# Attention's table of centred rows and means: the residual on TensorE, squares and copies on ScalarE

**Profile.** The page is one execution under the profiler, slowest core; times in us unless marked ns, Lnnn a source line. Parts: engine busy times, 40 slices in busy tenths (PEclk is TensorE's granted clock), DMA queues, the critical chain, the costliest instruction groups (busy, mean ns, idle before and its releaser), DMA issues. The chain is left out here.

```text
span 2839.4 us, 53985 instructions
## 1 busy us (share of the span) xinstructions
PE 2232.1 (79%) x19601; PEld 1926.0 (68%) x19601; DVE 2382.5 (84%) x5888; ACT 917.6 (32%) x1685; POOL 1867.0 (66%) x1876
## 2 busy tenths in 40 slices
PE   0566767119999999999999999999999999998000
PEld 0355555118888888888888888888888888887000
DVE  9899999977888888888888888888888888887476
ACT  0355555132322323322232323222222322232254
POOL 6543331047777777777777777777777777777574
PEclk9957766559999999999999999999999999999555
DMA  2211110111222222222222222222222222221343
GB/s 77 71 27 25 28 24 17 33 59 43 65 51 54 62 55 53 58 59 53 53 64 51 54 58 58 51 54 59 58 51 54 61 55 54 58 59 36 110 120 94
DMA packets 185642, 158.36 MB, mean 56 GB/s; under 512 B 87184, under 2 KB 164416, under 8 KB 184032
## 3 DMA queue, kind: packets, MB, share of 16 engines
q1 hardware_dynamic: 109600, 115.42, 13.5%
q0 software_dynamic: 58464, 35.81, 8.5%
q10 hardware_dynamic: 17392, 4.35, 0.7%
HBM read 99.57 MB, written 55.87 MB: 55 GB/s over the span
## 5 line engine op out<-in xcount | busy, mean ns | idle before, releaser
L698 POOL DMA_INDIRECT key_b<-node_table,src_i x1568 | 1538.2, 981 | 478.1 <-issue 478.1
L815 PE MATMUL ps_sort<-piece,work 128*128 128x256 bf16 x12288 | 1408.0, 273 | 14.9 <-DVE work L1241 14.9
L815 PEld LDWEIGHTS ps_sort<-piece,work 128*128 128x128 bf16 x12288 | 1190.7, 98 | 190.9 <-issue 57.8
L981 ACT ACTIVATE ex<-expo 128x136 f32<-128x136 f32 x128 | 40.5, 316 | 1242.9 <-DVE expo L1320 1242.9
L1340 DVE TENSOR_TENSOR shared<-iota,shared 128x1024 bf16<-128x1024 bf16 x512 | 319.6, 682 | 0.0
L676 POOL DMA_INDIRECT shared<-vocabulary_rows,ids x128 | 152.9, 1194 | 236.6 <-DVE X L1155 185.1
L815 PE MATMUL ps_att<-piece,work 128*128 128x256 bf16 x2304 | 267.0, 273 | 0.0
L1241 DVE TENSOR_SCALAR work<-near_code 128x640 bf16<-128x640 bf16 (+1 forms) x1024 | 255.3, 321 | 0.0
L1258 DVE TENSOR_TENSOR shared<-ps_sort,low_mask 128x512 f32<-128x512 f32 x256 | 165.0, 686 | 101.3 <-PE ps_att L815 77.6
L815 PEld LDWEIGHTS ps_att<-piece,work 128*128 128x128 bf16 x2304 | 224.0, 98 | 25.5
L1094 DVE TENSOR_TENSOR key_b<-key_a 128x1024 f32<-128x1024 f32 (+1 forms) x176 | 197.6, 1168 | 1.5
(11 more groups left out here) (259 smaller groups left out, 2565.9 us busy)
## 6 DMA issues: line engine op xcount, KB each, us to landing
spare<-row_codes SPq DMA_DIRECT2D x96, 320.0 KB
slot_rows<-orow SPq DMA_DIRECT2D x128, 204.0 KB, 2.0
key_b<-node_table,src_i POOLq DMA_INDIRECT x1568
expert_rows<-y_out SPq DMA_DIRECT2D x64, 256.0 KB
big<-expert_rows SPq DMA_DIRECT2D x8, 2048.0 KB, 7.9
spare<-row_codes SPq DMA_DIRECT2D x32, 256.0 KB
vocabulary_rows<-big SPq DMA_DIRECT2D x4, 1088.0 KB
result<-shared ACTq DMA_DIRECT2D x8, 512.0 KB, 9.7
```

Source lines behind the costliest of these rows:

```text
L698: pool.indirect_dma_start(grow[:, i % GROW, c, :], None, table, bass.IndirectOffsetOnAxis(ap=gidx[:, i * CH + c:i * CH + c + 1], axis=0)). ...
L815: m = pe.matmul(ps_own[s][:, c, :] if c < 4 else ps_fifth[s], onehot[:, s, l, c * P:(c + 1) * P], piece[:, k, l, :, :].rearrange("p f l -> ...
```

**Timings so far.**

| what | value |
|---|---|
| time, median of 3 | 2844.52 us |
| profiled execution, its own time | 2841.15 us |
| its span | 2839.4 us |
| busy over the span: PE / DVE / ACT / POOL | 2232.1 / 2382.5 / 917.6 / 1867.0 us |
| 300 to 480 us (attention under the sort): PE / DVE / ACT busy | 125.83 / 172.93 / 100.98 us of 180 |
| granted TensorE clock there | 0.69 |
| last exchange of the sort ends | about 587 us |

**Reference program.**

```python
def reference(x, tok_W, q_weight, W_gat, ..., edge_index):          # x (64, 256) token numbers below 4360
    h = where(x != 0, take(tok_W.T, x), 0)                          # (64, 256, 64)
    n = layernorm(h)                                                # over the 64, no gain or offset
    att = sigmoid((n @ q_weight) @ n^T)                             # 256 x 256 within each of the 64 sequences
    h = h + att @ n
    return h + ffn(layernorm(h).reshape(16, 1024, 64), ...)         # h: 16384 tokens x 64

def ffn(x, W_gat, att_src, att_dst, b_gat, ln_gamma, ln_beta, W1, b1, W2, b2, edge_index):
    M = 16384
    h = (x.reshape(M, 64) @ W_gat).reshape(M, 4, 4)                 # heads x experts
    loops = arange(M)
    src, dst = concat([edge_index[0], loops]), concat([edge_index[1], loops])      # 262144 + 16384 edges
    a_src, a_dst = (h * att_src).sum(-1), (h * att_dst).sum(-1)
    e = leaky_relu(a_src[src] + a_dst[dst], 0.2)
    ee = exp(e - segment_max(e, dst)[dst])
    alpha = ee / (segment_sum(ee, dst)[dst] + 1e-16)
    agg = segment_sum(h[src] * alpha[:, :, None], dst).reshape(M, 16) + b_gat
    scores = layernorm(agg, ln_gamma, ln_beta).reshape(M, 4, 4).mean(1)
    topk_s, topk_i = top_k(scores, 2); w = softmax(topk_s)
    out = 0
    for ei in range(4):
        g = where(topk_i == ei, w, 0).sum(-1)
        out += g * (gelu(x @ W1[ei] + b1[ei]) @ W2[ei] + b2[ei])
    return out
```

**Patch.** The vocabulary table now holds, per entry, the row's mean and centred row (65 floats) and the normalised row (64). VectorE sums the rows and the squares of the vocabulary (GpSimd did, by halving sums), and ScalarE centres and scales them. In each pair TensorE adds the centred row to the attention value by a matmul with the identity; ScalarE squares the sum, copies it out of PSUM, adds the mean back for the residual kept in `X`, and scales the copy for the layer norm; VectorE only sums the squares and takes the reciprocal of the root. The parts of the pairs are spread over 20 units more of the plan. After the sort, the second rest is taken off behind the making of the codes and indices, and the third bf16 piece behind the copy of the codes. New semaphores and waits whose name alone changes are left out here, as is the memset of row 0.

```diff
-    vtab = [nc.dram_tensor(f"vocabulary_rows{n}", [VOCAB, 2 * D], F32, kind="Internal").ap() for n in range(2)]
+    VROW = 2 * D + 1
+    vtab = [nc.dram_tensor(f"vocabulary_rows{n}", [VOCAB, VROW], F32, kind="Internal").ap() for n in range(2)]
     self_keys = nc.dram_tensor("self_keys", [NTOK, 1], F32, kind="Internal").ap()
...
         xn2T = big
-        vrow = big[:, 0:(VB + 1) * 2 * D].rearrange("p (j f) -> p j f", f=2 * D)
+        vrow = big[:, 0:(VB + 1) * (VROW + 1)].rearrange("p (j f) -> p j f", f=VROW + 1)
+        v_mid, v_row = vrow[:, :, 1:1 + D], vrow[:, :, D + 2:VROW + 1]
         vsq = big[:, 4608:4608 + (VB + 1) * D].rearrange("p (j f) -> p j f", f=D)
-        vtree = big[:, 6912:6912 + (VB + 1) * D // 2].rearrange("p (j f) -> p j f", f=D // 2)
         y_ring = big[:, :].rearrange("p (s k f) -> p s k f", s=2, k=16)
...
         shared = sb("shared", [P, 8192])
-        erow = shared[:, 0:RING * 4 * 2 * D].rearrange("p (r t f) -> p r t f", r=RING, t=4)
-        erow_q = shared[:, 0:RING * 4 * 2 * D].rearrange("p (r s q d) -> p r s q d", r=RING, s=2, q=4)
-        xnT = shared[:, 2048:2304]
-        qT = shared[:, 2304:2816].rearrange("p (n s t) -> p n s t", n=2, s=2)
-        att = shared[:, 2816:3840].rearrange("p (m f) -> p m f", m=2)
-        xn2 = shared[:, 3840:4096].rearrange("p (t d) -> p t d", d=D)
+        erow = shared[:, 0:RING * 4 * VROW].rearrange("p (r t f) -> p r t f", r=RING, t=4)
+        erow_pair = shared[:, 0:RING * 4 * VROW].rearrange("p (r s f) -> p r s f", r=RING, s=2)
+        e_norm = erow_pair[:, :, :, D + 1:3 * D + 1]
+        e_mid = [erow_pair[:, :, s, at:at + D] for s in range(2) for at in (1, 3 * D + 1)]
+        e_mean = [erow_pair[:, :, s, at:at + 1] for s in range(2) for at in (0, 4 * D + 1)]
+        xnT = shared[:, 2064:2320]
+        qT = shared[:, 2320:2832].rearrange("p (n s t) -> p n s t", n=2, s=2)
+        att = shared[:, 2832:3856].rearrange("p (m f) -> p m f", m=2)
+        xn2 = shared[:, 3856:4112].rearrange("p (t d) -> p t d", d=D)
+        x_sq = shared[:, 4112:4368].rearrange("p (t d) -> p t d", d=D)
         hot = shared[:, 0:2 * HUNIT * P].bitcast(BF16).rearrange("p (s u n b) -> p s u n b", s=2, u=HUNIT, b=2)
...
                 plan.append((t - 0.1, "top turn", bit // 13 ^ 1))
-        plan.append((42.0, "vocabulary", 0))
+        plan += [(17.0, "vocabulary sum", 0), (33.0, "vocabulary squares", 0), (38.5, "vocabulary", 0)]
         BEAT0 = 75.0
-        BEAT = (t - 75.0 - BEAT0) / (PAIRS + 1)
+        BEAT = (t - 55.0 - BEAT0) / (PAIRS + 1)
         for b in range(-1, PAIRS + 1):
...
                                   ("normal", -1, 0.25), ("value", 0, 0.3), ("normalT", -1, 0.4), ("query", 1, 0.45),
-                                  ("normalC", -1, 0.47), ("queryT", 1, 0.55), ("sum", 0, 0.6), ("gat", -1, 0.62),
-                                  ("rows", -1, 0.7), ("root", 0, 0.75), ("scale", 0, 0.95)):
+                                  ("normalC", -1, 0.47), ("queryT", 1, 0.55), ("middle", 0, 0.6), ("gat", -1, 0.62), ("sum", 0, 0.64), ("squares", 0, 0.7),
+                                  ("rows", -1, 0.7), ("root", 0, 0.77), ("scale", 0, 0.95)):
                 if 0 <= b + lag < PAIRS:
...
             sp.dma_start(self_low[SELF0:P, :], self_keys.rearrange("(p t) o -> p (t o)", t=EB)).then_inc(self_back, 16)
-            sp.wait_ge(vocab_done, 1)
-            for n in range(2):
-                for m in range(2):
-                    half, to = slice(m * D, (m + 1) * D), slice((m ^ n) * D, ((m ^ n) + 1) * D)
-                    sp.dma_start(vtab[n][0:VB * P, to].rearrange("(p j) f -> p j f", j=VB), vrow[:, 0:VB, half]
+            for what, at in (("middle", (slice(0, D + 1), slice(D, VROW))), ("row", (slice(D + 1, VROW), slice(0, D)))):
+                if what == "middle":
+                    sp.wait_ge(vocab_centred, 1)
+                    sp.wait_ge(vocab_mean, 1)
+                    of = (slice(0, D + 1), slice(1, D + 2))
+                else:
+                    sp.wait_ge(vocab_done, 1)
+                    of = (slice(D + 2, VROW + 1), slice(D + 2, VROW + 1))
+                for n in range(2):
+                    sp.dma_start(vtab[n][0:VB * P, at[n]].rearrange("(p j) f -> p j f", j=VB), vrow[:, 0:VB, of[n]]
                                  ).then_inc(vocab_out, 16)
-                    sp.dma_start(vtab[n][VB * P:VOCAB, to], vrow[0:VREST, VB, half]).then_inc(vocab_out, 16)
+                    sp.dma_start(vtab[n][VB * P:VOCAB, at[n]], vrow[0:VREST, VB, of[n]]).then_inc(vocab_out, 16)
...
             zeroed = Chain(pool, vocab_chain)
-
-            def sum_rows(of, to):
-                zeroed.step(pool.tensor_tensor(vtree, of[:, :, 0:D // 2], of[:, :, D // 2:D], ALU.add))
-                for d in (16, 8, 4, 2):
-                    zeroed.step(pool.tensor_tensor(vtree[:, :, 0:d], vtree[:, :, 0:d], vtree[:, :, d:2 * d], ALU.add))
-                return pool.tensor_tensor(to, vtree[:, :, 0], vtree[:, :, 1], ALU.add)
-
-            pool.wait_ge(vocab_in, 16)
-            pool.wait_ge(vocab_rest, 16)
-            zeroed.step(pool.memset(vrow[0:1, 0, 0:D], 0.0))
-            zeroed.step(sum_rows(vrow[:, :, 0:D], vsum[:, 0, :]))
-            zeroed.step(pool.tensor_scalar(vsum[:, 1, :], vsum[:, 0, :], -1.0 / D, None, ALU.mult))
-            pool.tensor_tensor(vrow[:, :, D:2 * D], vrow[:, :, 0:D],
-                               vsum[:, 1, :].unsqueeze(2).broadcast_to([P, VB + 1, D]), ALU.add).then_inc(vocab_mid, 1)
             zeroed.mark(pool.memset(ident_f[:, :], 0.0))
...
                                pattern=[[-1, P]], channel_multiplier=1).then_inc(consts, 1)
-            pool.wait_ge(vocab_sq, 1)
-            sum_rows(vsq, vsum[:, 2, :]).then_inc(vocab_var, 1)
+            pool.wait_ge(vocab_in, 16)
+            pool.memset(v_row[0:1, 0, :], 0.0).then_inc(vocab_zero, 1)
...
                         for k in range(2):
+                            pe.matmul(ps_value[:, (2 * s + k) * D:(2 * s + k + 1) * D], ident_f[:, :],
+                                      e_mid[2 * s + k][:, n % RING, :], start=True, stop=False)
                             for m in range(2):
...
                                                  att[:, m, (2 * s + k) * P:(2 * s + k + 1) * P],
-                                                 erow_q[:, n % RING, s, 1 + m, :], start=(m == 0), stop=(m == 1))
+                                                 e_norm[:, n % RING, s, m * D:(m + 1) * D], start=False, stop=(m == 1))
                     last.then_inc(value_mm, 1)
...
             act.wait_ge(vocab_mid, 1)
-            act.activation(vsq[:, :, :], vrow[:, :, D:2 * D], ACT.Square).then_inc(vocab_sq, 1)
+            for n in range(VB + 1):
+                m = act.activation(v_mid[:, n, :], v_row[:, n, :], ACT.Identity, bias=vsum[:, 1, n:n + 1])
+            m.then_inc(vocab_centred, 1)
+            act.wait_ge(vocab_centred, 1)
+            act.activation(vsq[:, :, :], v_mid, ACT.Square).then_inc(vocab_sq, 1)
             act.wait_ge(vocab_var, 1)
...
             act.activation(vsum[:, 3, :], vsum[:, 2, :], ACT.Sqrt, bias=eps[:, 0:1], scale=1.0 / D).then_inc(vocab_std, 1)
+            act.wait_ge(vocab_rstd, 1)
+            for n in range(VB + 1):
+                m = act.activation(v_row[:, n, :], v_mid[:, n, :], ACT.Copy, scale=vsum[:, 3, n:n + 1])
+            m.then_inc(vocab_done, 1)
...
                         act.activation(att[:, m, :], ps_att[m][:, :], ACT.Sigmoid).then_inc(att_ready, 1)
+                if what == "middle":
+                    act.wait_ge(value_mm, n + 1)
+                    act.activation(x_sq.rearrange("p t d -> p (t d)"), ps_value[:, 0:4 * D], ACT.Square).then_inc(square_ready, 1)
+                    if n >= 1:
+                        act.wait_ge(norm2_mm, n)
+                    act.activation(xn2.rearrange("p t d -> p (t d)"), ps_value[:, 0:4 * D], ACT.Copy).then_inc(mid_ready, 1)
+                if what == "sum":
+                    act.wait_ge(mid_ready, n + 1)
+                    for c in range(4):
+                        m = act.activation(X[:, 4 * n + c, :], xn2[:, c, :], ACT.Identity, bias=e_mean[c][:, n % RING, :])
+                    m.then_inc(sum_ready, 1)
                 if what == "frontT":
...
                     for c in range(4):
-                        m = act.activation(xn2[:, c, :], X[:, 4 * n + c, :], ACT.Identity, scale=rstd[:, c:c + 1],
-                                           bias=shift[:, c:c + 1])
+                        m = act.activation(xn2[:, c, :], xn2[:, c, :], ACT.Copy, scale=rstd[:, c:c + 1])
                     m.then_inc(norm2_ready, 1)
...
                     act.wait_ge(var_ready, n + 1)
-                    act.activation(std[:, :], mv[:, :, 1], ACT.Sqrt, bias=eps[:, 0:1]).then_inc(std_ready, 1)
-
-            act.wait_ge(table_back, 16)
-            for k in range(PIECES):
-                if k >= 1:
-                    act.wait_ge(rest_ready, k)
```

(76 more changed lines are left out.)

**Outcome.** Run time went up by 0.69%.

The changed kernel takes 2861.3 us (median of 4 runs, 2858.68 to 2863.86) where the kernel before took 2841.69 us beside it: ratio 1.0069, interval 1.0051 to 1.0087. It is 20 us slower. It was forecast to be 35 us faster.

The account below looks back on a forecast made before the run. VectorE was taken to bound the kernel up to the sort's end. Terms 34 + 9 - 8 - 3 + 7 = 39 us, less 4 us absorbed by the batch loop, gave 35 us faster: 2810 us, range 2793 to 2830.

Parts of the forecast that it names:

- VectorE bounds the sort: Up to the sort's end, VectorE runs exchanges nearly back to back, so what it loses there shortens the stage directly.
- 34 us of net work off VectorE: In attention and vocabulary work before the sort's end: 50 us removed from VectorE, 16 us of reductions added.
- The 9 us in front of the old sum: VectorE's idle time before the residual sum in the pairs, 9 us, counted as removed with the sum.
- Both engines still fit: In each pair of about 12 us, TensorE's four more matmuls (380 ns each) and ScalarE's 2.2 us more still fit.
- 8 us of new waits: VectorE's waits in the pairs because the squares come later than the sum did, charged at 8 us.
- The hand-over behind the sort: Codes and indices fill VectorE's 8.84 us idle gap before the second bf16 piece: 7 us gained.
- The way to slower: Longer TensorE and ScalarE chain misses its slot: 1.5 us in each of 32 pairs, sort delayed, about 2855 us; chance 0.05.

**Why the prediction was wrong.**

The main cause of the 20 us is the four f32 identity matmuls that each pair of sequences gained on TensorE. They stand in a serial loop (value matmuls, transpose and query on TensorE; copies, root and sigmoids on ScalarE; then the next value matmuls) that had almost no slack. Without them the changed kernel took 2818.46 us, a ratio of 0.9897 to the kernel before, where the change as a whole has 1.0069, and one turn of the loop at the lower clock level (1.2 GHz) took 12.34 us for 14.05 us. Four matmuls of that size put into the kernel before, and nothing else, made it 31 us slower (1.0104) and the turn 13.76 us for 12.06 us.

- **VectorE bounds the sort, so work taken from it shortens the stage.** True of the kernel before only by a hair. Its exchanges ran nearly back to back, and the pairs came every 12.58 us; the loop beside it took 12.06 us at the lower clock level. Once the loop was 14.05 us, VectorE was no longer the bound, and what was taken from it turned into idle time.
- **34 us of net work off VectorE.** About right: 50.1 us of groups went, and the 32 reductions cost 13.3 us (417 ns each, 350 ns was forecast) and the two of the vocabulary 2.5 us each. The page of the profile has 40.8 us less busy time over the span; exchanges of the first 100 us also became faster (below).
- **The 9 us in front of the old sum, counted as a gain.** Misread: 8.63 of these 8.8 us were one wait ahead of the first pair, for the attention value that TensorE makes from the first gathered rows. That wait is still there, 20.35 us after the change.
- **"Both engines still fit", and 8 us of new waits.** This is the step that failed. It compared ScalarE's and TensorE's work with the length of a pair, each by itself, and neither was full: 102.88 and 130.51 us busy of the 180 us from 120 to 300 us even after the change. But the two wait for each other in turn within a pair, so their serial times add. In front of the squares, the root's reciprocal and the sort's transposes VectorE stood idle 94 us up to 560 us (61.9 + 8.6 + 23.6), where the sum, the reciprocal and the transposes had cost 20 us (8.8 + 1.1 + 10.2). The forecast had 8 us of new wait in place of the old 9; it became 74 us more, 12 of them ahead of the first pair. The price of the four matmuls, 380 ns each, was near by luck: 380 ns is the mean of one record, each such matmul leaves two that overlap, and four of them took 1.7 us.
- **The hand-over behind the sort gives 7 us, partly absorbed.** The 7 us were right and nothing was absorbed: with that reordering alone the kernel took 2832.36 us beside 2839.4 us, ratio 0.9975.
- **The way to slower.** The rival was named and its mechanism is what happened: a longer chain through TensorE and ScalarE that misses its slot in every pair, 1.5 us each, for 2855 us. Measured were 61.9 us of wait in front of the squares. Less the 20.35 us ahead of the first pair it is 1.3 us in each of the 31 others, and the pairs came 1.54 us further apart (14.12 for 12.58 us); the time was 2861 us. The mistake was to give it one chance in twenty without adding up the loop.

The sizes by separate runs against the kernel before: TensorE's four matmuls +31 us, ScalarE's six operations +4.5 us (2849.95 us), the hand-over -7 us. These parts do not add up to the whole, since VectorE bounds the stage as long as the loop is short, and the loop does once it is long. Taken out of the changed kernel, the identity matmuls are worth 49 us (1.0069 less 0.9897), for 31 us when put into the kernel before, where the first half microsecond of each turn was slack. Without them, what is left of the change is 27 us faster than the kernel before, with the sort ending 14 us earlier (573.10 for 587.24 us): the greater part of the 35 us forecast.

What costs is time that stands in the loop, and not the amount of work. With all work kept and the value matmuls started behind the first of two sigmoids instead of both, a turn went from 14.05 to 13.56 us and the kernel to 2841.83 us beside 2839.4 us. With ScalarE's square, copy and sum ahead of its query copy the turn was 13.76 us and the time 2847.9 us, since ScalarE then waited 1.24 us for the table-row matmuls instead; so only 0.3 us of the turn came from ScalarE. No run moved all four identity matmuls ahead of the wait for the sigmoids, although they need only the gathered rows and TensorE stands idle 2.06 us there; 14.05 less 1.7 us would make the turn some 12.35 us, an estimate from these rows.

The clock does not explain the difference. The turns compared here (12.06 us before the change, 14.05 us after it, 12.34 us without the identity matmuls, 13.76 us in the kernel before with four more, 13.56 us with the earlier start) all ran at the lower level by the durations of their matmuls; there the value matmuls of a turn took 5.2 us with four more and 3.5 us without. Later the clock changed between its levels in every kernel; the granted clock from 230 to 480 us averaged 0.69 before, 0.68 after, 0.69 without the identity matmuls and 0.68 in the kernel before with four more. No run held the clock at the upper level throughout.

**What to carry to other kernels.**

When work is moved off the busiest engine, add up the serial chain that it moves into, in the order of the engines' queues and at the clock that the rows show, and compare that sum with the time of one turn; the busy share of an engine in such a chain says nothing of its slack. The sign of a loop that has taken over is a constant distance between its turns as long as the clock stays the same (14.05 us here, in most of the first eight turns) while every engine shows idle time. Matmuls that look free at 391 ns a record are dear where each side waits for the other; and a wait that can end one step earlier may be worth as much as the work removed.

**What the runs showed of the hardware.**

Taking GpSimd's vocabulary arithmetic away made VectorE's exchanges faster. From 12 us to the first pair the exchanges of the kernel before and after are the same, and these groups of the kernel before

```profile
L1094 DVE TENSOR_TENSOR key_b<-key_a 128x1024 f32<-128x1024 f32 x22 | 32.0, 1497 | 0.3
...
L1096 DVE SCALAR_TENSOR_TENSOR key_a<-key_b 128x512 f32<-128x512 f32 x8 | 12.3, 1580 | 0.1
```

took this after the change:

```profile
L1114 DVE TENSOR_TENSOR key_b<-key_a 128x1024 f32<-128x1024 f32 x22 | 26.1, 1226 | 0.3
...
L1116 DVE SCALAR_TENSOR_TENSOR key_a<-key_b 128x512 f32<-128x512 f32 x8 | 5.2, 691 | 0.1
```

With the other groups of exchanges it is 85 us before and 69 us after, 16 us that nobody had counted. The Trainium skill, SBUF — State Buffer, section "SBUF: two separate sides", has VectorE operations with two SBUF inputs and GpSimd operations that read SBUF share a port pair as an exclusive lock. The trace agrees, with 691 ns for 1580; and in the kernel before itself two such exchanges took 1.29 us together at 81.28 us, when GpSimd had no arithmetic left.

That gain was lost at once. VectorE came to its first pair 11 us sooner (87.0 us for 98.2 us) and then waited, since the gathers start no earlier to speak of. From the timelines of the changed kernel, GpSimd and VectorE:

```profile
83.50 2.17 POOL L672 DMA_INDIRECT shared<-vocabulary_rows,ids  x1 [58.02 <-DMA vocabulary_rows<-big]
```

```profile
107.38 0.42 DVE L1187 TENSOR_REDUCE var<-shared 128x4 f32<-128x256 f32 x1 [20.35 <-ACT shared L924]
```

The first gather of the kernel before started at 86.46 us. The vocabulary's stores began at 30.46 us for 62.92, but moved for the most part some 80 to 100 GB/s where those of the kernel before moved 217: the same 4.5 MB in pieces of 256 and 260 bytes, now in rows of 516 bytes for rows of 512. No run tried the row length alone. The Trainium skill, DMA: Bandwidth & Descriptors, section "How a descriptor splits into AXI transactions", says by the vendor's account that a transaction must start from an address aligned to 256 bytes, and counts extra fetched bytes where a descriptor does not; most pieces of a 516-byte row do not start on such an address. The traces show a lower rate, which would fit, but not the transactions, so the cause of the lower rate is not shown.
